# The shared expert's passes moved by one group, and most matmuls with ones replaced by sums on VectorE

## The chip, the core and the metric

The kernel runs on one NeuronCore of a Trainium2 chip. The core has TensorE (PE in the profile; its weight loads are listed apart as PEld), VectorE (DVE), ScalarE (ACT), GpSimd (POOL) and SyncE (SP), which issues most transfers. TensorE writes its results into PSUM, eight banks of 128 x 512 float32; everything else lies in SBUF. The engines run their own instruction streams in order and meet at semaphores. The metric is the device time of one execution in microseconds (us), as a median of several runs; less is better.

## What is computed

A transformer block in float32 on 8 x 256 tokens of width 512: attention on a context, then a mixture of experts with a shared expert. Attention is over channels: q is one batch of the normalised x as heads of 32 channels, so each head has 512 queries and 512 keys.

```
x = x + attn(layernorm(x), ctx, ctx, lens)
    attn: s = SCALE * log(len);  p = softmax(s * q^T k, over keys);  out = p v
x = x + moe(layernorm(x))
    moe:  logits = xt @ gate_w;  top 2 of 8 experts, at most CAP tokens each
          h = gelu(buf @ w1[e] + b1);  y = h @ w2[e] + b2 + gelu(buf @ wd[e]) @ wu[e]
          sh = gelu(xt @ sw1 + sb1) @ sw2 + sb2 + gelu(xt @ swd) @ swu
          out = routed + 0.2 * sh
```

## The kernel before

**Tiling.** The 2048 rows of x are 16 groups of 128 rows (`GROUPS`). A group of attention is 128 channels, that is 4 heads (`GH`), and 512 keys in 4 blocks (`QT`), so 16 units of 128 keys x 512 queries (`UNITS`). For each unit there is a `score` (the product with the queries in the partitions, whose row maximum VectorE takes, L1431 and L1116) and an `exp` (the product with the keys in the partitions, L1463, and the exponential on ScalarE, L913, into one of `NPH` = 8 float32 buffers `prob`). The four exponentials of a block of keys then go through `values`: four matmuls with the values (L1482, k = 1) and four matmuls with a matrix of ones (`ones_f`, k = 0), which add up the probabilities over the keys; each of the four heads has its own 32 columns of the array. Both are float32, and accumulate over the four blocks of a group in two PSUM banks: 2 and 3 for odd groups, 4 and 5 for even ones. Then `average` (four reciprocals `den`, `attn`, `resid`) and `norm2` on VectorE close the group; `tokens` turns the rows (L1494), makes the gate's logits (L1502) and the bf16 parts `xth` and `xtl` that the shared expert reads.

**The shared expert.** Its products are made from bf16 parts in three terms. A pass `p` covers 256 rows, two groups, 8 passes in all: `shared_up` is the low-rank product (L1513), and 16 blocks `up` of 12 matmuls with 256 columns (L1526), each followed by a GELU and a copy on ScalarE (L947, L952) and a subtraction on VectorE (L1233). `shared_down` is, for each of the pass's two groups, 16 steps of 3 matmuls (L1543). Their results go out as `y`.

**Order.** Nothing schedules at run time. `work_order()` writes one list of units by hand, and each engine's program walks that list and takes the units it has a part in. A generator is a stream of units; `one_of(streams, n)` takes the next n of the first stream. Two groups make a window `w`: `open_window(w)` closes the last group of the window before beside the downs of pass w-2; `scores_and_up(w)` runs the ups of pass w-1 beside the scores of the window; `exponentials_and_down(w)` runs the exponentials of groups 2w and 2w+1, with 16 down steps of pass w-1, one at every second exponential. Scores and exponentials share the PSUM banks 0 and 1, used in turns; the first 8 scores (`EARLY`) of an even group run earlier in banks 4 and 5, in turns. A score or exponential waits until the last user of its bank has been read.

**After attention** come `open_window(8)`, the ups of pass 7 with the rest of the routing beside them, the downs of pass 7 with the first expert's weights and gathered rows arriving beside them, and then the eight experts (from L1606 on), 756 of the 1480 us. In window 0 GpSimd also makes the low parts of the shared expert's weights (`w_lo`, L819), in quarters that `split_quarter` starts; the last of the float32 quarters lies in `late_stage`.

## Time and profile before

| | us |
|---|---|
| median of three runs | 1480.55 (1477.87 to 1480.86) |
| the profiled execution | 1481.66 |
| its span in the trace | 1479.8 |
| PE busy | 1398.7 (95%) |
| DVE, ACT, POOL busy | 783.7 (53%), 700.5 (47%), 223.9 (15%) |

The span is what the trace covers, 1.9 us less than the profiled execution's time. Busy times of PE overlap with the end of the next matmul, so what a step costs is read from the distance between starts. A row of the timeline gives the start, the length, the engine, the line, what is written and read, how many instructions were merged (x8 is four float32 matmuls, each recorded as two), and in brackets the idle time before it and who ended it. The releaser is inferred.

### The profile page before, as it was taken

To read this page: it belongs to the slowest core of one execution; us is meant where nothing else is said; L and a number is where in the kernel's file an instruction comes from. 1 tells how busy PE (TensorE), PEld (TensorE's weight loads), DVE (VectorE), ACT (ScalarE), POOL (GpSimd) and SP (SyncE) were. 2 spreads that over 40 slices of the span, in tenths; PEclk is the share of its full clock that TensorE was granted. 3 is DMA by queue.
4 is the path that set the end of the run, shared out by engine and by line. 5 is a ranking of instruction groups with operands and counts; after the bars stand their busy time and mean duration, and the time that the engine had idled before them with its cause. 6 is when DMAs were issued, how large, how long until landed. Compare 5 with 4: busy or idle time off the path is not lost.

```text
span 1479.8 us, 27501 instructions
## 1 busy us (share of the span) xinstructions
PE 1398.7 (95%) x11521; PEld 982.8 (66%) x11592; DVE 783.7 (53%) x1263; ACT 700.5 (47%) x1039; POOL 223.9 (15%) x219
## 2 busy tenths in 40 slices
PE   5778999999999999999999999999999999999996
PEld 1154453727264453627588888998888888888884
DVE  6875766647564756755561643616345273451620
ACT  4737373654647373753543534435344453433511
POOL 4620000000000000063200302112021120210202
PEclk9989999999999999999999999999999999999998
DMA  9412212131222212213822634526354263441402
GB/s 287 164 43 73 72 38 78 29 93 50 86 58 72 72 51 57 81 17 63 287 86 88 172 107 131 132 91 174 94 142 131 89 160 104 136 127 59 97 1 36
DMA packets 93213, 145.44 MB, mean 98 GB/s; under 512 B 15529, under 2 KB 36153, under 8 KB 93090
## 3 DMA queue, kind: packets, MB, share of 16 engines
q1 hardware_dynamic: 80802, 118.47, 24.8%
q0 software_dynamic: 12288, 25.21, 10.1%
q8 instruction: 92, 1.51, 0.4%
q14 instruction: 31, 0.25, 0.1%
HBM read 109.47 MB, written 34.15 MB: 97 GB/s over the span
## 4 chain that ended last, share of the span: by engine, by line
PE 74%; issue 12%; DVE 5%; ACT 3%; POOL 3%; DMA 2%; POOLq 0%; SPq 0%; ACTq 0%; another core or an unknown queue 0%; DVEq 0%
PE banks L1618 23%; PE banks L1643 23%; PE banks L1526 9%; PE banks L1543 5%; PE banks L1431 3%; PE banks L1482 3%; POOL slot_table L845 1%; PE banks L1580 1%; PE banks L1658 1%; PE banks L1513 1%; ACT hidden L913 1%; DVE rowmax L1116 1%; PE banks L1502 1%; PE banks L1463 1%; DMA split_parts<-hidden 1%
## 5 line engine op out<-in xcount | busy, mean ns | idle before, releaser
L1643 PE MATMUL banks<-hidden,w2h 128*128 128x0 bf16 x2048 | 324.5, 276 | 0.0
L1643 PEld LDWEIGHTS banks<-hidden,w2h 128*128 128x128 bf16 x2048 | 198.3, 98 | 29.3
L913 ACT ACTIVATE hidden<-banks,scales 128x512 f32<-128x512 f32 x256 | 163.7, 685 | 91.8 <-PE banks L1463 76.2
L1643 PE MATMUL banks<-hidden,w2l 128*128 128x0 bf16 x1024 | 198.5, 276 | 0.0
L1116 DVE TENSOR_REDUCE rowmax<-banks 128x1 f32<-128x512 f32 x256 | 170.1, 681 | 39.0 <-PE banks L1431 38.4
L1004 ACT ACTIVATE hf<-banks,b1cols 128x640 f32<-128x640 f32 x128 | 101.7, 794 | 180.3 <-PE banks L1618 165.2
L1249 DVE TENSOR_TENSOR w1l<-stage,w1h 128x2048 bf16<-128x2048 f32 x32 | 73.3, 2292 | 198.7 <-ACT w1h L978 198.7
L1543 PE MATMUL banks<-w2h,hidden 128*128 128x512 bf16 x499 | 174.8, 379 | 1.0 <-issue 0.2
L1618 PE MATMUL banks<-etl,w1h 128*128 128x0 bf16 x1024 | 136.8, 277 | 0.0
L1618 PE MATMUL banks<-eth,w1h 128*128 128x0 bf16 x1024 | 136.7, 276 | 0.0
L1618 PE MATMUL banks<-eth,w1l 128*128 128x0 bf16 x1024 | 136.1, 276 | 0.0
L1010 ACT ACTIVATE yT<-banks 128x640 f32<-128x640 f32 x32 | 22.5, 704 | 192.4 <-PE banks L1643 192.4
L1431 PE MATMUL banks<-KS,QS 96*128 96x512 bf16 x240 | 94.0, 400 | 17.6 <-DVE rowmax L1116 10.2
L1618 PEld LDWEIGHTS banks<-etl,w1h 128*128 128x128 bf16 x1024 | 100.3, 98 | 15.7
L1618 PEld LDWEIGHTS banks<-eth,w1l 128*128 128x128 bf16 x1024 | 100.0, 98 | 15.4
L1643 PEld LDWEIGHTS banks<-hidden,w2l 128*128 128x128 bf16 x1024 | 99.9, 98 | 15.2
L1618 PEld LDWEIGHTS banks<-eth,w1h 128*128 128x128 bf16 x1024 | 99.4, 98 | 15.6
L1242 DVE TENSOR_TENSOR hidden<-hf,hidden 128x640 bf16<-128x640 f32 x128 | 105.7, 826 | 4.4
L1463 PEld LDWEIGHTS banks<-QS,KS 128*128 128x128 bf16 x256 | 20.3, 98 | 129.8 <-issue 64.3
L1240 DVE CAST hidden<-hf 128x640 bf16<-128x640 f32 x128 | 63.3, 494 | 78.3 <-ACT hf L1004 78.2
L1463 PE MATMUL banks<-QS,KS 128*128 128x512 bf16 x224 | 80.5, 395 | 24.4 <-ACT hidden L913 17.5
L861 POOL DMA_INDIRECT xg<-normed_rows,slots x40 | 41.3, 1032 | 372.0 <-PE banks L1580 355.6
(181 smaller groups left out, 2012.9 us busy)
## 6 DMA issues: line engine op xcount, KB each, us to landing
stage<-in_L_ffn_w SPq DMA_DIRECT2D x64, 1024.0 KB, 5.3
split_parts<-hidden SPq DMA_DIRECT2D x16, 512.0 KB, 2.9
QS<-split_parts SPq DMA_DIRECT2D x48, 128.0 KB, 2.5
KS<-split_parts SPq DMA_DIRECT2D x48, 128.0 KB, 2.8
xin<-in_x SPq DMA_DIRECT2D x16, 256.0 KB, 2.8
cin<-in_ctx SPq DMA_DIRECT2D x16, 256.0 KB, 2.9
out_rows<-xin SPq DMA_DIRECT2D x16, 256.0 KB, 2.0
normed_rows<-x2r SPq DMA_DIRECT2D x16, 256.0 KB, 2.0
```

Of the source, the lines that this page charges most:

```text
L913: ac.activation(prob[n % NPH], bank(score_bank[unit]), ACT.Exp, scale=scales[:, g // 2:g // 2 + 1]).then_inc(s_exp, 1)
L1004: ac.activation(by_half(hf[n % 2][:, :]), PB[:, b0:b0 + 2, 0:CAP].rearrange("p j (c r) -> p j c r", r=HP), ACT.Gelu, bias=b1cols[:, e * FB ...
L1116: dv.reduce_max(rowmax[g % 2][:, i:i + 1], bank(score_bank[unit]), X_AXIS).then_inc(s_max, 1)
L1240: link(dv.tensor_copy(hh[:, fb, :], hf[n % 2][:, :]))
L1242: dv.tensor_tensor(hl[:, fb, :], hf[n % 2][:, :], hh[:, fb, :], ALU.subtract).then_inc(s_hl, 1)
L1249: dv.tensor_tensor(lo, stage[j % NST][:, :].rearrange("p (a w) -> p a w", w=512), hi, ALU.subtract).then_inc(s_wlo, 1)
L1431: mm(bank(score_bank[unit]), QS[s][0:96, h, t * P:t * P + P], KS[s][0:96, h, :], start=True, stop=True).then_inc(s_score, 1)
L1463: mm(bank(score_bank[unit]), KS[s][:, h, t * P:t * P + P], QS[s][:, h, :], start=True, stop=True).then_inc(s_st, 1)
L1526: issued = mm(bank(b)[:, 0:PASS], weights[:, kb, f0:f0 + P], data[:, kb, :], start=n == 1, stop=n == 3 * KB)
L1543: issued = mm(bank(b_down), a[:, fb, cols], w[:, fb, :], start=False, stop=(fb, k) == (FB - 1, 2))
L1618: issued = mm(half_of(bank(b0 + j)).shape_from_register(bank_cols(e, j)), weights[:, kb, f0:f0 + P], half_of(data[:, kb, :], j).shape_from ...
L1643: issued = mm(half_of(bank(b0 + j)).shape_from_register(bank_cols(e, j)), w[:, fb, rows], half_of(a[:, fb, :], j).shape_from_register(slot ...
```

## The change

**Passes.** `FIRST = [0, 1, 3, ..., 15, 16]` makes nine passes: pass 0 is group 0 alone, pass 8 group 15 alone, and the seven between them are pairs (1,2), (3,4) to (13,14). The ups of a single group have 128 columns. A window is now `exponentials_and_down(w)` and then `up_pass(w)`. The ups of pass w need groups 2w-1 and 2w, the latter closed beside the exponentials of group 2w+1; group 2w+1 is closed beside the ups. All 32 down steps of pass w-1 lie beside the 32 exponentials. The scores move too: of an even group 8 run beside the exponentials before it and 8 beside the ups; of an odd group the first 8 beside the ups and the last 8 (`LATE`) beside the exponentials of the even group. The 8 early ones all use bank 4, the 8 late ones bank 3, so each of them waits for the maximum of the one before.

**Sums.** For groups 2 to 15 VectorE adds the probabilities of the first three blocks of keys: four additions a group, 128 x 1024 float32 each, into `prob_sum` (the old `late_stage`). The step `ones` then makes eight matmuls with ones, four on `prob_sum` and four on the last block, in place of sixteen. A `prob` buffer is free when the values and the addition have read it; ScalarE waits for that.

```diff
@@ work_order
-    def value_step(n):
-        g, t = divmod(n, QT)
-        for k in range(2):
+    def value_step(g, t):
+        for k in range(2) if g < 2 else (1,):
             add("values", g, t, k)
-            yield
+        if g >= 2 and t == QT - 1:
+            add("ones", g)
...
     def exponentials_and_down(w):
-        downs = [shared_down(w - 1, 0)] if w else []
+        downs = [shared_down(w - 1, c) for c in range(len(groups_of(w - 1)))] if w else []
+        last = w == WINDOWS - 1
         for k, g in enumerate((2 * w, 2 * w + 1)):
...
-                side = [average(g - 1), norm2(g - 1), rows2(g - 1)]
...
+                side = [average(g - 1), norm2(g - 1), tokens(g - 1), rows2(g - 1)]
+                if not last:
+                    score = scores((g + 1) * UNITS, (g + 1) * UNITS + EARLY)
+            else:
+                side = [] if last else [prepare(g + 2), prepare(g + 3)]
+                score = scores((g + 1) * UNITS + (UNITS - LATE if w else 4), (g + 2) * UNITS)
+            for i in range(UNITS):
+                if w:
+                    ready_sums(g * UNITS + i - 1)
+                    if i % 2 and GH <= i < 3 * GH:
+                        sums.append((g * UNITS + i, (g, i // GH, i % GH // 2)))
+                add("exp", g, i)
+                if k == 0 or i >= UNITS - EARLY:
+                    next(score, None)
...
-                if i % 2:
-                    one_of(downs)
+                one_of(downs)
...
+    def up_pass(w):
+        a, b = 2 * w, 2 * w + 1
...
+        score, rows = (next_scores(), max_rows(a + 2)) if more else (iter(()), iter(()))
+        chain = [average(b), norm2(b), tokens(b), rows2(b)]
+        for n, _ in enumerate(shared_up(w)):
+            if n >= 1:
+                next(score, None)
+                if n <= EARLY // 2:
+                    next(score, None)
+            if n == 1:
+                value_step(b, QT - 1)
...
+            if n >= 2:
+                one_of(chain, 2)
+            if not more and n >= 12:
+                one_of(placed, 2)
+                if not chain:
+                    one_of(routing, 3)
...
-    routing = [route(1)]
-    for n, _ in enumerate(shared_up(7)):
-        one_of(routing, 4 if n < 5 else 2 if n == 5 else 0 if n == 6 else 6)
+    for _ in shared_up(PASSES - 1):
+        one_of(routing, 2)
@@ banks
                 if unit[0] == "score" and i < EARLY and g % 2 == 0 and g:
-                    score_bank[unit] = 5 - i % 2
-                    if i >= 2:
-                        score_before[unit] = ("score", g, i - 2)
+                    score_bank[unit] = 4
+                    if i:
+                        score_before[unit] = ("score", g, i - 1)
+                elif unit[0] == "score" and i >= UNITS - LATE and g % 2 and g > 1:
+                    score_bank[unit] = 3
+                    if i > UNITS - LATE:
+                        score_before[unit] = ("score", g, i - 1)
@@ ScalarE, exp
+                    if n >= 2 * UNITS + NPH:
+                        was_g, was_i = divmod(n - NPH, UNITS)
+                        if was_i // GH < QT - 1:
+                            act.wait_ge(s_sum, sum_no(was_g, was_i // GH, was_i % GH // 2))
+                        else:
+                            act.wait_ge(s_ones, was_g - 1)
@@ VectorE
+                elif kind == "sum":
+                    _, g, t, j = unit
+                    pairs = slice(2 * j * L, 2 * j * L + 2 * L)
+                    dve.wait_ge(s_exp, g * UNITS + t * GH + 2 * j + 2)
...
+                    dv.tensor_tensor(prob_sum[:, pairs], prob_pairs[j] if t == 1 else prob_sum[:, pairs],
+                                     prob_pairs[t % 2 * 2 + j], ALU.add).then_inc(s_sum, 1)
@@ TensorE
+                elif kind == "ones":
+                    g = unit[1]
+                    pe.wait_ge(s_sum, sum_no(g, QT - 2, 1))
+                    last = g * UNITS + (QT - 1) * GH
+                    for k in range(2):
+                        for h in range(GH):
+                            issued = mm(bank(3 if g % 2 else 5)[HD * h:HD * h + HD, :], ones_f[:, :],
+                                        prob[(last + h) % NPH] if k else prob_sum[:, h * L:h * L + L], start=k == 0, stop=k == 1)
```

**On TensorE, at the hand-over from group 4 to group 5** (window 2; QS1 and KS1 hold group 5's operands, VT0 group 4's values, VT1 group 5's). Before:

```order
L1463 MATMUL banks<-QS1_62,KS1_66 128x512 [waits s_exp,s_row] x2
L1543 MATMUL banks<-w2h,hidden 128x512 [waits s_hl]
L1543 MATMUL banks<-w2l,hidden 128x512
L1543 MATMUL banks<-w2h,hidden 128x512
L1482 MATMUL banks<-hidden,VT0_69 32x512 x4
L1463 MATMUL banks<-QS1_62,KS1_66 128x512 [waits s_exp] x2
L1543 MATMUL banks<-w2h,hidden 128x512 [waits s_hl]
L1543 MATMUL banks<-w2l,hidden 128x512
L1543 MATMUL banks<-w2h,hidden 128x512
L1482 MATMUL banks<-hidden,ones_f 32x512 [waits s_row,s_logit,s_vtc,s_exp]
L1482 MATMUL banks<-hidden,ones_f 32x512 x3
```

And now:

```order
L1502 MATMUL banks<-QS1_62,KS1_66 128x512 [waits s_exp,s_row]
L1592 MATMUL banks<-w2h,hidden 128x512
L1592 MATMUL banks<-w2l,hidden 128x512
L1592 MATMUL banks<-w2h,hidden 128x512
L1521 MATMUL banks<-hidden,VT0_69 32x512 [waits s_exp]
L1521 MATMUL banks<-hidden,VT0_69 32x512 x3
L1532 MATMUL banks<-late_stage_71,ones_f 32x512 [waits s_sum]
L1532 MATMUL banks<-late_stage_71,ones_f 32x512 x3
L1532 MATMUL banks<-hidden,ones_f 32x512 x4
L1502 MATMUL banks<-QS1_62,KS1_66 128x512 [waits s_exp,s_row]
```

One exponential, one down step (three matmuls) alternate now, where two exponentials came in a row; the ones of a whole group stand together behind the values of its last block.

**On VectorE, beside the exponentials of group 5** (xin0 is group 4, whose average is taken; rowmax0 belongs to the early scores of group 6). Before:

```order
L1133 RECIPROCAL rden_75<-banks 128x128 [waits s_out,s_pv]
L1133 RECIPROCAL rden_75<-banks 128x128 x3
L1137 TENSOR_TENSOR rden_75<-banks,rden_75 128x512 [waits s_den]
L1142 TENSOR_TENSOR xin0_54<-xin0_54,rden_75 128x512 [waits s_attn]
L1063 BN_STATS stat_81<-xin0_54 128x6 [waits s_out]
L1068 BN_AGGR mv_82<-stat_81 128x2 [waits s_dve]
L1073 TENSOR_SCALAR mv_82<-mv_82 128x1 [waits s_dve]
L1116 TENSOR_REDUCE rowmax0_72<-banks 128x1 [waits s_score]
L1148 TENSOR_SCALAR x2_0_76<-xin0_54,mv_82 128x512 [waits s_x2t,s_rstd2]
```

And now, from BN_AGGR on:

```order
L1086 BN_AGGR mv_82<-stat_81 128x2 [waits s_dve]
L1155 TENSOR_TENSOR late_stage_71<-hidden 128x1024 [waits s_ones,s_exp]
L1091 TENSOR_SCALAR mv_82<-mv_82 128x1 [waits s_dve]
L1155 TENSOR_TENSOR late_stage_71<-hidden 128x1024 [waits s_exp]
L1134 TENSOR_REDUCE rowmax0_72<-banks 128x1 [waits s_score]
L1181 TENSOR_SCALAR x2_0_76<-xin0_54,mv_82 128x512 [waits s_x2t,s_rstd2]
L1134 TENSOR_REDUCE rowmax0_72<-banks 128x1 [waits s_score]
L1155 TENSOR_TENSOR late_stage_71<-late_stage_71,hidden 128x1024 [waits s_sum,s_exp]
L1134 TENSOR_REDUCE rowmax0_72<-banks 128x1 [waits s_score] x2
L1202 CAST xth0_50<-x2t_80 128x4x128 [waits s_up,s_x2tc]
L1208 TENSOR_TENSOR xtl0_52<-x2t_80,xth0_50 128x4x128 [waits s_dve]
L1155 TENSOR_TENSOR late_stage_71<-late_stage_71,hidden 128x1024 [waits s_sum,s_exp]
```

The four additions stand among the closing of group 4 and the maxima of group 6, and the making of xth and xtl has moved in.

## Rows read from the trace of the kernel before

**Rows 1.** Busy time by stretch: start:end, us, PE, PEld, DVE, ACT, POOL, PEclk, DMA, GB/s.

```profile
0.00:75.40 75.40, 49.76 (x258) 13.46 (x266) 56.79 (x94) 44.86 (x58) 42.64 (x48) 0.98 0.68 221
75.40:125.20 49.80, 39.17 (x296) 28.19 (x290) 37.06 (x68) 21.80 (x43) 10.88 (x10) 0.90 0.09 32
125.20:165.60 40.40, 37.53 (x230) 10.31 (x235) 20.37 (x38) 25.86 (x41) 2.73 (x4) 1.00 0.27 82
...
248.30:289.90 41.60, 41.49 (x322) 30.73 (x323) 30.30 (x60) 20.25 (x41) 1.54 (x2) 1.00 0.19 49
289.90:331.00 41.10, 37.49 (x231) 10.39 (x235) 20.93 (x39) 26.40 (x42) 2.53 (x4) 1.00 0.28 79
...
621.10:661.00 39.90, 36.70 (x232) 10.65 (x237) 19.51 (x60) 25.42 (x41) 19.14 (x20) 1.00 0.05 14
661.00:696.80 35.80, 33.99 (x272) 26.78 (x273) 23.34 (x78) 13.26 (x24) 16.45 (x17) 1.00 0.26 31
696.80:723.70 26.90, 23.61 (x139) 11.85 (x146) 10.41 (x8) 13.96 (x17) 7.92 (x8) 1.00 0.94 299
```

**Rows 2.** Waits of PE from 248.33 to 331.02 us: in total, times, longest.

```profile
PE banks L1463 <- ACT hidden L913: 2.0, 4, 1.2
PE banks L1463 <- DVE rowmax L1116: 0.6, 1, 0.6
PE banks L1431 <- DVE rowmax L1116: 0.6, 1, 0.6
```

**Rows 3.** Timeline of PE: one step with ones alone, and one behind values.

```profile
295.82 0.38 PE L1543 MATMUL banks<-w2h,hidden 128*128 128x512 bf16 x1
296.13 1.06 PE L1482 MATMUL banks<-hidden,ones_f 128*32 128x512 f32 x8
297.13 0.61 PE L1463 MATMUL banks<-QS,KS 128*128 128x512 bf16 x2
...
327.62 1.07 PE L1482 MATMUL banks<-hidden,VT 128*32 128x512 f32 x8
328.50 1.04 PE L1482 MATMUL banks<-hidden,ones_f 128*32 128x512 f32 x8
```

**Rows 4.** Timeline of PE: two ups' first terms, and eight 128-column matmuls.

```profile
266.64 0.60 PE L1526 MATMUL banks<-xth,w1h 128*128 128x256 bf16 x4
...
268.17 0.60 PE L1526 MATMUL banks<-xth,w1h 128*128 128x256 bf16 x4
...
713.00 0.62 PE L1580 MATMUL banks<-identb,xg 128*128 128x128 bf16 x8 [0.93 <-DMA xg<-normed_rows,slots]
713.46 0.38 PE L1543 MATMUL banks<-w2h,hidden 128*128 128x512 bf16 x1
```

**Rows 5.** Groups of VectorE by shape, whole span: busy us, mean ns, idle before.

```profile
L1116 DVE TENSOR_REDUCE rowmax<-banks 128x1 f32<-128x512 f32 x256 | 170.1, 681 | 39.0 <-PE banks L1431 38.4
...
L1249 DVE TENSOR_TENSOR w1l<-stage,w1h 128x2048 bf16<-128x2048 f32 x32 | 73.3, 2292 | 198.7 <-ACT w1h L978 198.7
...
L1142 DVE TENSOR_TENSOR xin<-xin,rden 128x512 f32<-128x512 f32 x16 | 11.1, 692 | 0.5
...
L1169 DVE CAST xth<-x2t 128x512 bf16<-128x512 f32 x16 | 7.7, 484 | 13.3 <-ACT x2t L921 13.3
```

**Rows 6.** Timeline of VectorE: the closing of an even group, its first and last rows.

```profile
313.10 3.39 DVE L1133 RECIPROCAL rden<-banks 128x128 f32<-128x128 f32 x4 [9.64 <-PE banks L1482]
...
321.27 0.68 DVE L1160 TENSOR_TENSOR x2r<-x,x2r 128x512 bf16<-128x512 f32 x1
```

**Rows 7.** Timeline of PE where window 0 passes into window 1.

```profile
84.90 1.11 PE L1494 MATMUL banks<-ident,x 128*128 128x128 f32 x4 [4.33 <-DVE x L1148]
86.70 1.87 PE L1502 MATMUL banks<-gate,x2t 128*128 128x8 f32 x8 [0.69 <-ACT x2t L921]
```

**Rows 8.** Timeline: VectorE's last step of the routing, and PE's first of the experts.

```profile
688.50 0.17 DVE L1346 COPY entry<-weight 128x4 f32<-128x4 f32 x1
...
723.66 0.46 PE L1606 MATMUL banks<-eth,wdh 128*32 128x160 bf16 x16 [2.17 <-ACT etl L987]
```

More of the change, by code:

```diff
@@ L204, in scores_and_up @@
-    def scores_and_up(w, late):
-        a = 2 * w
-        def late_scores():
-            for _ in late:
-                yield
-            if w == 1:
-                add("parts", a)
-        score = itertools.chain(late_scores(), scores((a + 1) * UNITS, (a + 2) * UNITS))
-        rows = max_rows(a)
-        for n, _ in enumerate(shared_up(w - 1)):
-            if n >= (6 if w == 1 else 3):
-                next(rows, None)
-            next(score, None)
-            if w == 1 and n < 8:
-                next(score, None)
-            if w == 1 and n == 9:
-                add("b2_parts")
-                add("wu", E)
-        for _ in score:
-            pass
-        add("parts", a + 1)
+    sums = []
@@ L228, in exponentials_and_down, with ready_sums @@
+    def ready_sums(done):
+        while sums and sums[0][0] <= done:
+            add("sum", *sums.pop(0)[1])
     def exponentials_and_down(w):
[L229 removed]
+        downs = [shared_down(w - 1, c) for c in range(len(groups_of(w - 1)))] if w else []
+        last = w == WINDOWS - 1
         for k, g in enumerate((2 * w, 2 * w + 1)):
[L231 removed]
+            score, rows = iter(()), max_rows(g + 1)
             if k == 1:
[L233 to L256 removed]
@@ new lines, in exponentials_and_down @@
+                side = [average(g - 1), norm2(g - 1), tokens(g - 1), rows2(g - 1)]
[12 more added lines that the diff above has]
+                    next(score, None)
+                if k == 0 and w:
+                    if i == LATE + 1:
+                        add("parts", g + 1)
+                    elif i > LATE + 1:
+                        next(rows, None)
+                if w == 0:
+                    if k * UNITS + i in QUARTERS:
+                        split_quarter(2 + QUARTERS.index(k * UNITS + i))
+                    else:
+                        low_piece()
+                    if k == 1 and i == 2:
+                        add("wd", E)
+                    if k == 1 and i == UNITS - 5:
+                        add("fills", 1)
+                if i >= 2 * k:
+                    one_of(side, 2)
+                if last:
@@ L269, in exponentials_and_down, with next_scores @@
             if k == 0 and w == 0:
                 add("parts", 1)
-                for _ in rows:
-                    pass
-            while side:
-                one_of(side)
+            for _ in rows if k == 0 else ():
+                pass
+            one_of(side, 99)
         one_of(downs, 99)
+    def up_pass(w):
+        a, b = 2 * w, 2 * w + 1
+        more = w < WINDOWS - 1
+        def next_scores():
+            for _ in scores((a + 2) * UNITS + EARLY, (a + 3) * UNITS):
+                yield
+            add("parts", a + 2)
+            for _ in scores((a + 3) * UNITS, (a + 4) * UNITS - LATE):
+                yield
+        score, rows = (next_scores(), max_rows(a + 2)) if more else (iter(()), iter(()))
[7 more added lines that the diff above has]
+                value_step(b, QT - 1)
+            if more and n in (2, 3):
+                add("turn_v", a + n)
+                if a + 4 < GROUPS and n == 3:
+                    add("load", a + 4)
+                    add("c_load", a + 4)
+            if n >= 7:
+                next(rows, None)
+            if w == 0:
+                if n % 2:
+                    low_piece()
+                if n == 7:
+                    add("b2_parts")
+                    add("wu", E)
+            if n >= 2:
[4 more added lines that the diff above has]
+                    one_of(routing, 3)
+        one_of(chain, 99)
+        if a + 5 < GROUPS:
+            add("load", a + 5)
+            add("c_load", a + 5)
+        for _ in score:
+            pass
+        for _ in rows:
+            pass
@@ L369, in first_weights, with last_downs @@
             add("e_split", q)
-    def last_down():
-        for c in range(GPP):
-            yield from shared_down(7, c)
+    def last_downs():
+        for p in range(PASSES - 2, PASSES):
+            for c in range(len(groups_of(p))):
+                yield from shared_down(p, c)
     add("experts")
@@ L377, in work_order @@
     turning = turn_slots(0)
[L378 to L379 removed]
+    for i, _ in enumerate(beside(last_downs(), first_weights())):
+        if i >= 32:
             next(turning, None)
```

197 lines of the change are left out of this document (75 added, 122 removed).

## The prediction, made before the changed kernel was run

> **What bounds the kernel now.** I read the busy times by stretch first, then the waits of TensorE, then the timeline. In a steady window, from 248.3 to 331.0 us, TensorE is busy 41.49 of 41.60 us beside the ups and 37.49 of 41.10 beside the exponentials [rows 1]. The window takes 82.7 us, and windows 2 to 6 have the same period. TensorE stands still for 3.7 us of it: 2.0 for ScalarE at the first exponentials, the rest mostly for row maxima [rows 2]. VectorE is busy 30.30 and 20.93 us, 51.2 in all [rows 1], and waits 9.6 us for the last values before it can close a group [rows 6]. So TensorE's own work is the bound, and VectorE has 31 us to spare in each window. The first 125 us are different: TensorE is busy 49.76 of 75.40 and 39.17 of 49.80 us, the latter at a granted clock of 0.90 [rows 1], because the last group of window 0 has to be closed before the first ups can start.
>
> **What is removed.** A step of four matmuls with ones that stands alone starts 0.31 us behind the last down matmul, 0.10 more than that matmul needs, and holds TensorE until 297.13: 1.10 us. Behind a step of values it costs 328.50 - 327.62 = 0.88 us [rows 3]. A window of two groups has eight such steps now, seven alone and one behind values: 7 x 1.10 + 0.88 = 8.6 us. After the change each group has two, both behind values: 4 x 0.88 = 3.5 us. That is 5.1 us a window, and 35.7 us over the seven windows with additions. All of it is TensorE time, so all of it lies on the path.
>
> **What the single groups add.** An up of 256 columns has a period of 1.53 us with one 512-column matmul (0.22) in it, so it costs 1.31 us [rows 4]. An up of 128 columns does not occur. The nearest row has eight bf16 matmuls of 128 columns with a weight load each in 0.46 us, 0.058 each [rows 4]; twelve take 0.69 us. With the low-rank product counted as a seventeenth block, two passes of one group cost 2 x 17 x 0.69 = 23.5 us against 17 x 1.31 = 22.3 for one of two: 1.2 us more. If the columns brought nothing it would be 22 us more; the row of the same shape decides for 1.2.
>
> **What VectorE gets.** An addition of 1024 float32 elements is not in the trace. The two-input rows are 692 ns for 512 elements and 2292 ns for 2048 [rows 5]; between them 1024 elements take 1.23 us, with 0.69 as the lower and 2.29 as the upper bound. Eight a window are 9.8 us, so VectorE has 61 us of work to TensorE's 79.0 - 5.1 = 73.9. In total it fits. What matters is where it stands. Beside the exponentials of an odd group VectorE now has: the closing of the group before (8.9 us from the first reciprocal to the end, two maxima within [rows 6]), eight maxima at about 0.6 apart, four additions, and xth and xtl: 18 to 19 us, and the closing cannot begin before that group's ones are done, 4.6 us into the half window. TensorE has 23.1 us of work there (16 exponentials 3.5, 16 down steps 10.4, four steps of values 4.4, ones 1.8, eight scores 1.7, turn and gate 1.3).
>
> **The new waits.** The early scores now follow each other in one bank, so the score at step i+1 waits for the maximum of step i, and that stands in VectorE's queue behind an addition. I went through the half window step by step with the durations above. TensorE reaches the second early score at 12.3 us; its maximum before ends at 13.8, as two additions (2.3 us) have gone in ahead: a wait of 1.5. Later additions cost 0.6 and 0.5. That gives 2.6 us of waiting in this half. Queued behind a waiting score are the down step, the values and the next exponential, and ScalarE waits for that. In the other half (late scores, two groups prepared, four additions) the same walk gives 1.2 us at the last late score, 0.2 before it, and 0.7 at the start, where 2.0 us of waiting for ScalarE [rows 2] shrink because two scores and two down steps now stand before the third exponential. Beside the ups it gives about 0.8. Together 5.5 us against 3.7 now.
>
> A steady window is then 73.9 + 5.5 = 79.4, say 79.2 us, **3.5 us less than now**.
>
> **The stretches, against 723.7 us at the experts' start now.** (1) To the last exponential of group 1: 75.4 now; the closing of group 0 gets xth and xtl (0.48 and 0.69 us [rows 5]) and the early scores are chained: 77. (2) Where 49.8 us lie now between that and window 1's exponentials [rows 1], 17 blocks of 0.69, 16 scores, values and group 1's closing take TensorE 20 us; VectorE has about 29 us (16 maxima 9.6, 16 subtractions 5, closing 9.6, low parts of b2 and wu 3.4, the rest 1.2) and starts its closing late: 30.5. (3) Window 1's exponentials, 40.4 us now [rows 1], get all 16 down steps in the first half (22 us); the second has none and is VectorE's 21.5: 43.5. (4) The first full ups: 31.8, the sum of 22.3, 3.5, 2.9, 0.9, 1.2 and 0.3 for rows, and 0.7 of waiting. (5) Five windows of 79.2: 396. So far 578.8. (6) The last exponentials: 39.9 us now with 16 of 32 down steps inside [rows 1]; 42.5. (7) Ups of pass 7 without scores, with two changes of ScalarE's table for the routing: 28.5. (8) Ups of pass 8: 11.7 of TensorE, but routing and parts on VectorE come to 0.9 a block: 13.5. (9) Three groups of downs, 31.6, where two were; five turns, 2.3; the last wait for ScalarE, 2.17 now [rows 8], 1.4: 35.3. The routing's last step is 24.5 us ahead of the first turned rows now [rows 4, 8]; then it has about 24 us of ups and downs to hide in, so at most 1 us is left of it. Sum 698.6, against 723.7: **25 us less**. The experts' 756 us are not touched.
>
> 1481.66 - 25 = 1456.6 for a profiled execution; that is 1.1 above the median of the runs shown, so 1456 for the median.
>
> As a check from the other side: work removed 35.7 - 1.2 = 34.5; idle time and slow clock of the first 165 us change little, since what the ups of pass 0 no longer wait for comes back as waiting for VectorE in (2) and (3), about 9 us gained less 10; the steady windows lose 9 of it again.
>
> **A rule weighed.** TensorE waited 4.33 us before the turn at 84.90; the eight small gate matmuls behind it took 1.87 us, and the mean clock of the stretch is 0.90 [rows 1, 7]: the lower of the two levels, 1.2 GHz, for part of it. The Trainium skill ("TensorE: Matmul & The Clock Gate", Part 1) says that the array is throttled by default and that activity releases it. By that rule stretches (2) and (3), where TensorE has 20 of 30 and 13 of 21 us of work, could stay at 1.2 GHz. The single waits that I expect there are under 2 us, against the 4.33 of the row, so I do not count on it.
>
> **Rivals.**
> - *VectorE is not felt.* If its lead at each seam absorbs the additions, waits stay near 2 us a window: 76 us, 16 less in (5), 1440. For it: 31 us to spare [rows 1]. Against: the single bank, which ties every score to VectorE's place in the queue. 0.14.
> - *VectorE is felt more.* Each seam starts with VectorE a few us behind, the additions and 0.9-us reciprocals fall ahead of scores: 8 to 9 us of waiting a window, 82.5: 1472. 0.15.
> - *The clock.* If TensorE runs (2) and the second half of (3) at 1.2 GHz, its work there doubles to 40 and 26 us, above VectorE's 30.5 and 21.5: 14 us more, 1470. 0.07.
> - *Slower than before.* Every addition delays the score behind it by its full 1.2 us through the one-bank chain, as does its wait on the exponential: 8 x 1.2 on top of 3.7 is 13.3 us a window where I take 5.5; over (3) and five windows that is 6 x 7.8 = 47 us more, so 1503. An addition costs TensorE 0.3 us in my walk ((5.5 - 3.7 + 0.6) / 8, with the 0.6 of the row maximum that goes); the 25 us are gone when it costs 25 / 48 = 0.5 us more, so the point is about 0.8 us each. Against: the additions come after exponentials that are already done, and TensorE has 1.1 us or more of other work at each step. 0.04.
>
> **The numbers.** 0.60 for the forecast, whose own range is 1447 to 1466. The rivals are 0.14, 0.15, 0.07 and 0.04. The range 1438 to 1474 leaves out the slower case, and the outer ends of the others. About 0.2% is what a measurement of this kernel can tell from no change, so 1477.6 to 1483.5 is no change: faster 0.93, same 0.03, slower 0.04.
>
> **What the profile after would show.** The matmuls with ones fall from 64 steps to 36, at 0.88 us apart in pairs. The additions have a mean near 1.23 us, 56 of them. A steady window has a period of 79 us. In TensorE's waits the row maximum has grown past ScalarE, at early and late scores. From the last exponential of group 1 to the first of group 2 it is 30 us. The experts start near 699 us. I am wrong if the period is under 77 or over 82, if an addition takes 1.5 us or more, or if the experts' 756 us move.

## The result, and the profile after

| | us |
|---|---|
| before, median of 8 runs beside it | 1479.81 (1477.34 to 1481.70) |
| after, median of 8 runs | 1494.29 (1493.18 to 1498.30) |
| ratio | 1.0104, 95% interval 1.0091 to 1.0116 |
| profiled execution after | 1491.47, span 1489.6 |
| predicted | 1456, range 1438 to 1474 |

The kernel became 1.0% slower where 1.6% faster was forecast, and lies outside the range. The experts' part takes 1489.6 - 734.85 = 754.8 us (756.1 before): the difference lies ahead of it. The experts start at 734.85, not at 698.6. By the stretches of the prediction:

| stretch | predicted | measured | miss |
|---|---|---|---|
| (1), (2) to window 1's exponentials | 107.5 | 108.3 | +0.8 |
| (3) exponentials of window 1 | 43.5 | 48.7 | +5.2 |
| (4) first full ups | 31.8 | 36.8 | +5.0 |
| (5) five windows | 396.0 | 414.3 | +18.3 |
| (6) last exponentials | 42.5 | 49.1 | +6.6 |
| (7) to (9) | 77.3 | 77.7 | +0.4 |

One thing has to be known to read the traces. Some matmul records are missing, and in the changed kernel, from window 1 on, one of them is that of a window's first exponential. In window 4 ScalarE takes three exponentials in a row from 361.91, but TensorE has two records for them:

```profile
359.04 0.60 PE L1574 MATMUL banks<-xth,w1l 128*128 128x256 bf16 x4
359.69 0.38 PE L1470 MATMUL banks<-KS,QS 96*128 96x512 bf16 x1
...
360.77 0.38 PE L1502 MATMUL banks<-QS,KS 128*128 128x512 bf16 x1
...
362.74 0.38 PE L1502 MATMUL banks<-QS,KS 128*128 128x512 bf16 x1
```

```profile
361.91 1.93 ACT L929 ACTIVATE hidden<-banks,scales 128x512 f32<-128x512 f32 x3
```

The first one fits in the 0.2 us between the last up, whose last term ends at 359.48, and the late score at 359.69. The table counts a window from there, 1.3 us ahead of the first recorded exponential; the rows below are cut at the recorded one.

The busy times by stretch after, which answer to [rows 1] (start:end, us, PE, PEld, DVE, ACT, POOL, PEclk, DMA, GB/s):

```profile
156.90:195.10 38.20, 35.60 (x287) 26.57 (x286) 25.24 (x52) 20.19 (x42) 0.66 (x1) 0.94 0.11 35
324.80:360.80 36.00, 33.41 (x287) 24.97 (x286) 24.74 (x52) 20.77 (x43) 1.53 (x2) 1.00 0.18 45
360.80:407.60 46.80, 42.74 (x237) 15.46 (x240) 33.99 (x56) 27.06 (x41) 3.44 (x4) 1.00 0.29 80
609.40:657.20 47.80, 41.09 (x232) 15.05 (x235) 31.55 (x75) 25.91 (x40) 21.10 (x20) 1.00 0.24 66
```

A steady window is the second and third row together: 82.9 us, of which PE is busy 76.2. Before it was 82.7 with 79.0. So TensorE did lose work, at least 2.8 us a window, and stands still for as much more. (It is more than 2.8: a lone matmul is listed as 0.39 us where it takes 0.22 in a row, so waits count in part as busy time. A kernel below with the same matmuls and few waits is busy 74.9.) The waits of PE in that window, 324.77 to 407.63 us (total, times, longest), beside [rows 2]:

```profile
PE banks L1470 <- DVE rowmax L1134: 5.4, 9, 1.2
PE banks L1540 <- DVE x L1181: 0.8, 1, 0.8
PE banks L1592 <- ACT hidden L929: 0.2, 1, 0.2
```

The wait for ScalarE is down to 0.2 us, and nearly all that is left is for VectorE. VectorE's own groups by shape say that nothing was mispriced there (busy us, mean ns, idle before):

```profile
L1155 DVE TENSOR_TENSOR late_stage<-late_stage,hidden 128x1024 f32<-128x1024 f32 x28 | 34.2, 1220 | 4.0 <-ACT hidden L929 4.0
L1155 DVE TENSOR_TENSOR late_stage<-hidden 128x1024 f32<-128x1024 f32 x28 | 33.8, 1212 | 0.0
```

Where the time goes is seen best where two scores follow one up. The timeline of PE, and under it that of VectorE in the same microseconds:

```profile
334.19 0.39 PE L1470 MATMUL banks<-KS,QS 96*128 96x512 bf16 x1
334.79 0.39 PE L1470 MATMUL banks<-KS,QS 96*128 96x512 bf16 x1 [0.21 <-DVE rowmax L1134]
...
337.33 0.39 PE L1470 MATMUL banks<-KS,QS 96*128 96x512 bf16 x1 [0.41 <-DVE rowmax L1134]
337.93 0.39 PE L1470 MATMUL banks<-KS,QS 96*128 96x512 bf16 x1 [0.21 <-DVE rowmax L1134]
...
340.57 0.38 PE L1470 MATMUL banks<-KS,QS 96*128 96x512 bf16 x1 [0.94 <-DVE rowmax L1134]
...
348.35 0.66 PE L1540 MATMUL banks<-ident,x 128*128 128x128 f32 x4 [0.78 <-DVE x L1181]
```

```profile
334.65 1.76 DVE L1166 RECIPROCAL rden<-banks 128x128 f32<-128x128 f32 x2
336.32 0.36 DVE L1262 TENSOR_TENSOR hidden<-hf,hidden 128x256 bf16<-128x256 f32 x1
336.60 1.28 DVE L1134 TENSOR_REDUCE rowmax<-banks 128x1 f32<-128x512 f32 x2
337.79 1.76 DVE L1166 RECIPROCAL rden<-banks 128x128 f32<-128x128 f32 x2
339.47 0.36 DVE L1262 TENSOR_TENSOR hidden<-hf,hidden 128x256 bf16<-128x256 f32 x1
339.75 1.28 DVE L1134 TENSOR_REDUCE rowmax<-banks 128x1 f32<-128x512 f32 x2
```

One step of VectorE here is two reciprocals, a subtraction and two maxima, without a gap between them: 336.60 to 339.75, 3.15 us. TensorE's step is one up and two scores, 1.31 + 0.43 = 1.74 us, 2.18 where a block of the context is turned in it. So TensorE runs at VectorE's pace for as long as the steps are double, and the whole stretch is still only 69% busy on VectorE (24.74 of 36.00). The idle time in brackets counts from the modelled end of the matmul before; by the distance between starts each such wait costs 0.17 us more (0.60 - 0.22 = 0.38 where 0.21 is listed). So the last two of the four double steps and the score right behind them cost 0.38 + 0.57 + 0.38 + 1.09 = 2.4 us, and the turn of the closed group's rows at 348.35 costs 0.95.

Beside the exponentials it is an addition together with the single bank. VectorE in window 4, at the second early score of a group, and TensorE:

```profile
392.29 1.21 DVE L1155 TENSOR_TENSOR late_stage<-hidden 128x1024 f32<-128x1024 f32 x1
393.41 0.15 DVE L1091 TENSOR_SCALAR mv<-mv 128x1 f32<-128x1 f32 x1
393.47 1.22 DVE L1155 TENSOR_TENSOR late_stage<-hidden 128x1024 f32<-128x1024 f32 x1
394.60 0.69 DVE L1134 TENSOR_REDUCE rowmax<-banks 128x1 f32<-128x512 f32 x1
```

```profile
392.90 0.38 PE L1470 MATMUL banks<-KS,QS 96*128 96x512 bf16 x1
...
395.35 0.39 PE L1470 MATMUL banks<-KS,QS 96*128 96x512 bf16 x1 [1.20 <-DVE rowmax L1134]
```

The first early score is written at 392.90; its maximum waits behind two additions until 394.60; the next score, in the same bank, starts at 395.35.

Window 1 shows the clock. TensorE has used up its 16 down steps, waits, and then works slowly (timeline of PE, then busy time of the stretch):

```profile
143.14 0.61 PE L1470 MATMUL banks<-KS,QS 96*128 96x512 bf16 x1 [4.11 <-DVE rowmax L1134]
...
144.63 1.94 PE L1521 MATMUL banks<-hidden,VT 128*32 128x512 f32 x8
...
152.84 1.94 PE L1521 MATMUL banks<-hidden,VT 128*32 128x512 f32 x8
```

```profile
140.00:156.90 16.90, 10.81 (x41) 3.42 (x42) 11.90 (x19) 5.87 (x9) 1.46 (x1) 0.62 0.15 48
```

Values take 1.94 us where they take 1.06 elsewhere, and the granted clock of these 17 us is 0.62. It is at the lower level, 1.2 GHz, from 140.8 to 147.6, and again from 151.0 to 161.2, 17 us in all; each time it falls while TensorE waits (4.11 us, and 2.12 us up to 152.30), and between the two it is at the upper one:

```profile
140.80:147.60 6.80, 4.46 (x16) 1.31 (x16) 4.58 (x8) 2.31 (x4) 1.46 (x1) 0.50 0.00 1
147.60:151.00 3.40, 2.11 (x13) 1.29 (x12) 2.88 (x5) 2.15 (x4) 0.00 (x0) 1.00 0.02 5
151.00:161.20 10.20, 8.54 (x34) 4.42 (x35) 5.03 (x10) 3.08 (x5) 0.00 (x0) 0.50 0.17 51
```

### The profile page after: what moved, and what is told of

The parts are those of the page before. It is cut to its first block, busy times and chain, and to the rows that moved or that the text cites. A ratio compares the mean times of both kernels' runs of the same rounds, so it can differ in the third digit from the quotient of the medians.

```text
span 1489.6 us, 27637 instructions
## 1 busy us (share of the span) xinstructions
PE 1382.1 (93%) x11514; PEld 984.4 (66%) x11572; DVE 833.6 (56%) x1337; ACT 716.8 (48%) x1072; POOL 234.9 (16%) x219
## 4 chain that ended last, share of the span: by engine, by line
PE 75%; DVE 15%; issue 3%; ACT 3%; POOL 1%; DMA 1%; POOLq 0%; SPq 0%; DVEq 0%; another core or an unknown queue 0%; ACTq 0%
PE banks L1667 23%; PE banks L1692 23%; PE banks L1574 9%; PE banks L1592 6%; DVE rowmax L1134 5%; PE banks L1521 3%; DVE rden L1166 3%; PE banks L1470 3%; DVE late_stage L1155 2%; PE banks L1502 2%; PE banks L1532 2%; PE banks L1629 1%; PE banks L1707 1%; ACT hidden L929 1%; ACT hf L965 1%
## 5 line engine op out<-in xcount | busy, mean ns | idle before, releaser
L929 ACT ACTIVATE hidden<-banks,scales 128x512 f32<-128x512 f32 x256 | 171.2, 686 | 140.5 <-PE banks L1502 130.5
L1592 PE MATMUL banks<-w2h,hidden 128*128 128x512 bf16 x496 | 181.5, 379 | 1.4 <-ACT hidden L929 1.1
L1470 PE MATMUL banks<-KS,QS 96*128 96x512 bf16 x240 | 94.0, 403 | 52.8 <-DVE rowmax L1134 46.9
L965 ACT ACTIVATE hf<-banks,sb1cols 128x256 f32<-128x256 f32 (+1 forms) x144 | 64.8, 450 | 110.5 <-PE banks L1574 110.0
L871 POOL DMA_INDIRECT xg<-normed_rows,slots x40 | 45.3, 1133 | 367.1 <-PE banks L1629 351.2
L1502 PE MATMUL banks<-QS,KS 128*128 128x512 bf16 x232 | 89.6, 391 | 8.6 <-ACT hidden L929 5.5
```

The lines of the kernel that those rows point to most:

```text
L929: ac.activation(prob[n % NPH], bank(score_bank[unit]), ACT.Exp, scale=scales[:, g // 2:g // 2 + 1]).then_inc(s_exp, 1)
L965: ac.activation(h_out, bank(b)[:, 0:w], ACT.Gelu, bias=sb1cols[:, fb:fb + 1]).then_inc(s_gelu, 1)
L1470: mm(bank(score_bank[unit]), QS[s][0:96, h, t * P:t * P + P], KS[s][0:96, h, :], start=True, stop=True).then_inc(s_score, 1)
L1502: mm(bank(score_bank[unit]), KS[s][:, h, t * P:t * P + P], QS[s][:, h, :], start=True, stop=True).then_inc(s_st, 1)
L1592: issued = mm(bank(b_down), a[:, fb, cols], w[:, fb, :], start=False, stop=(fb, k) == (FB - 1, 2))
```

## The experiments

All periods are means of the five windows from window 2's first exponential to window 7's, in one profiled execution of each kernel; 82.69 before, 82.86 after. "Ups" is the stretch from the low-rank product to the next exponential, "exponentials" the rest. In the changed kernel, and in the runs with the shift alone, with short additions and with two banks, the record of that exponential is missing, and the ups are counted to the end of the last up: 34.7 us after, where the recorded exponential gives 36.0. The expectations below use 36.0 and 46.9 for what is 34.7 and 48.2 here. Two theories stood at the start. (Q): the additions stand in VectorE's queue ahead of maxima, and TensorE pays for them. (A): the waits come from the arrangement of the scores, with additions or without.

**Shift alone.** `value_step` with `for k in range(2)` for all groups, no `ones` and no `sum` units, and the waits on them gone.

> The passes moved by one group and the new places of the scores, but all groups with their sixteen matmuls with ones in four steps, and no additions on VectorE. Two theories on the window of 82.9 us. (Q) The additions in VectorE's queue delay the row maxima, and TensorE waits for those about 8 us a window. Without additions the waits fall to 3 us, the ones bring back 5, so the window is 82.9 - 5 + 5 = 83 us and the kernel takes about 1494. (A) The waits come from the arrangement itself: eight scores beside each group's exponentials, one after each exponential and all in one bank, behind the closing or preparing of groups on VectorE. Then the 8 us stay, the ones come on top: 88 us a window and 1494 + 35 = 1529 us.

1491.61 us (1486.39 to 1493.14), ratio 1.0072 (1.0045 to 1.0099); period 83.30. By the numbers given, that is (Q): the waits fall, to 2.6 us for maxima and 0.8 before the turn in a window, as the ones come back. But it is also the first surprise: the shift by itself, which adds only 1.2 us of work, is 0.7% slower than before. And what is left is (A): five of its waits in a window lie beside the ups, where no addition stands, and they are those of the changed kernel (0.21, 0.41, 0.21, 0.93, and 0.78 before the turn).

**Sums alone.** The order of before; `ones` and `sum` units, semaphores and waits as in the changed kernel.

```diff
-        for k in range(2):
+        for k in range(2) if g < 2 else (1,):
             add("values", g, t, k)
             yield
+        if g >= 2 and t == QT - 1:
+            add("ones", g)
+            yield
```

> The kernel before, with its passes and its places of the scores, and only the sums: four additions a group on VectorE at the same places as in the changed kernel, and eight matmuls with ones a group in place of sixteen. Expected by (Q), additions delay the maxima wherever they stand beside early scores: the 5.1 us a window saved come back as waiting, 1475 to 1485 us. By (A), VectorE has room in this order (it waits 9.6 us for the last values), and most of the saving stays: 4 to 5 us a window over 7 windows, 1448 to 1455 us.

1510.00 us (1508.64 to 1512.99), ratio 1.0202 (1.0183 to 1.0221); period 86.24. Worse than both theories said. A part of it is the clock. Of its five windows only one has it at 1.00 throughout, and takes 84.94 us; the other four take 86.1 to 87.2, and each has 6.8 us at the lower level. Two of them (columns as above):

```profile
301.05:385.99 84.94, 76.19 (x520) 40.51 (x527) 59.83 (x106) 46.70 (x84) 4.98 (x6) 1.00 0.22 63
385.99:472.08 86.09, 78.83 (x520) 41.03 (x527) 59.82 (x106) 46.70 (x84) 4.98 (x6) 0.96 0.23 62
```

Timeline of its PE in the first of the two, at the start of an even group and at the early scores:

```profile
303.52 0.38 PE L1503 MATMUL banks<-QS,KS 128*128 128x512 bf16 x1 [1.23 <-ACT hidden L938]
...
310.07 0.39 PE L1503 MATMUL banks<-QS,KS 128*128 128x512 bf16 x1 [0.93 <-ACT hidden L938]
...
312.72 0.39 PE L1503 MATMUL banks<-QS,KS 128*128 128x512 bf16 x1 [0.62 <-ACT hidden L938]
...
332.15 0.39 PE L1471 MATMUL banks<-KS,QS 96*128 96x512 bf16 x1 [1.55 <-DVE rowmax L1141]
...
333.67 0.39 PE L1471 MATMUL banks<-KS,QS 96*128 96x512 bf16 x1 [0.91 <-DVE rowmax L1141]
...
336.00 0.39 PE L1471 MATMUL banks<-KS,QS 96*128 96x512 bf16 x1 [1.08 <-DVE rowmax L1141]
```

In that window TensorE waits 4.0 us for ScalarE at exponentials, seven times, where [rows 2] has 2.0 and four: steps of ones that stood between two exponentials have gone, and they gave ScalarE time (3.1 us of the 4.0 stay with the additions cut short, below). The waits of 0.9 to 1.6 at the early scores, which have two banks here, are VectorE's additions and closing.

**Additions cut short, in both orders.**

```diff
-  dv.tensor_tensor(prob_sum[:, pairs], ..., prob_pairs[t % 2 * 2 + j], ALU.add)
+  tiny = slice(2 * j * L, 2 * j * L + 8)
+  dv.tensor_tensor(prob_sum[:, tiny], ..., prob_pairs[t % 2 * 2 + j][:, 0:8], ALU.add)
```

> The changed kernel with every addition cut to 8 columns of each pair (the semaphores and the order stay), and with the first four of the eight matmuls with ones reading the last block's probabilities instead of the sum: the denominators are wrong, and the experts' part may differ with the routing, so the window's period and the experts' start are to be read, not the total. (Q): the 8 additions of 1.2 us leave VectorE's queue, TensorE's waits for maxima fall from 7.9 to 3 us, and the window takes 78 us. (A): waits stay, 81 to 82.9 us.

> The sums in the order of before, with every addition cut to 8 columns of each pair and the first four matmuls with ones on the last block's probabilities (wrong denominators; to be read in the window, not in the total). The run with the sums alone had windows of 85 to 87 us against 82.7 before, although TensorE had 5 us less to do. If the time of the additions is what delays maxima and buffers, the window falls to 79 us or less, 6 to 8 under the run with the sums alone. If it is the chain itself (exponential, addition, free buffer, next exponential) with its hand-overs, it stays above 82.

On the changed kernel: period 79.91, so the additions' time costs TensorE 2.95 us a window, 0.37 us each of their 1.22 (a short one still takes 0.16); experts' start 713.0 against 734.9. On the sums alone: period 81.90. That is 4.3 less than the mean, but 3.0 less than the window at full clock: 0.38 us an addition, the same as in the changed kernel. Each of the two was executed once. Neither reaches what (Q) said, 78 and 79, and neither stays where (A) had it. Waits of PE in one window of the first, 314.96 to 394.88 us:

```profile
PE banks L1471 <- DVE rowmax L1134: 2.7, 6, 0.9
PE banks L1541 <- DVE x L1182: 0.8, 1, 0.8
```

Four of the six waits for maxima are the same beside the ups as in the changed kernel, to the hundredth (0.21, 0.41, 0.21, 0.94), and so is the turn. (Q) holds beside the exponentials, (A) beside the ups.

**Two banks** for the scores beside exponentials. Bank 3 is free there, since the sums are now written only at a group's end.

```diff
-                    score_bank[unit] = 4
-                    if i:
-                        score_before[unit] = ("score", g, i - 1)
+                    score_bank[unit] = 3 if i % 2 and g > 2 else 4
+                    if i > (g > 2):
+                        score_before[unit] = ("score", g, i - 1 - (g > 2))
...
-                    score_bank[unit] = 3
+                    score_bank[unit] = 2 if i % 2 else 3
...
```

> The changed kernel with two banks for the scores that run beside exponentials: the late eight alternate between banks 3 and 2, the early eight of groups 4 and up between 4 and 3, so each waits for the maximum of the score before the last. If the single bank is what turns VectorE's place in the queue into waits, a score gets one more step (1.1 us) of slack: of the waits of 0.5 to 1.4 us in a window, 5.3 us in all beside the exponentials, about 4 go: 79 us a window, 1494 - 7 x 4 = 1466 us. If VectorE is simply late by more than a step, or the exponentials' own chain is what waits, it changes under 1 us a window: 1488 to 1494 us.

1478.20 us (1475.93 to 1479.28), ratio 0.9985 (0.9974 to 0.9996); period 80.25. The ups stay at 34.7, the exponentials fall from 48.15 to 45.55: 2.6 of the 4 us expected. The full additions stand in VectorE's queue here, so a second bank alone takes away nearly what cutting them short did (2.95). The longest wait left there is no longer for a bank but for the closed group's rows:

```profile
384.01 0.66 PE L1544 MATMUL banks<-ident,x 128*128 128x128 f32 x4 [1.43 <-DVE x L1181]
```

**Two edits of order on top of it**: one score beside every up, and the turn two places later.

```diff
                 next(score, None)
-                if n <= EARLY // 2:
-                    next(score, None)
...
-            if n >= 7:
+            if n >= 10:
                 next(rows, None)
```

```diff
     def tokens(g):
         yield
         yield
+        yield
+        yield
         add("turn", g)
```

> Two banks as in the run with two banks, and beside the ups one score at every step in place of two at steps 1 to 4 (the rows of the maxima follow from step 10). In every kernel with moved passes, with additions or without, TensorE loses 2.4 us a window at the four double steps (distances 0.38, 0.57, 0.38, 1.09 over the bare matmul) and 0.95 before the turn. If the double scores ask more of VectorE than a step holds, those 2.4 us go: the stretch of ups falls from 36.0 to 33.6 us, the window from 80.3 to 77.9, the kernel from 1478 to about 1463. If the closing of the odd group keeps VectorE late whatever the pace (theory of throughput), the waits move to later steps and it stays within 0.5 us a window, 1475 to 1480.

> Two banks as in the run with two banks, and only the turn of the closed group's rows, with its gate and parts, two places later in the chain of closing. TensorE waits 1.0 us beside the ups and 1.6 us beside the exponentials for the rows from VectorE. If one step is enough, both go: 80.3 - 2.5 = 77.8 us a window, 1478 - 17 = 1461 us. If the stretch is bound by VectorE behind it, the waits come back at the next score: 1473 to 1479.

> Both edits of the two runs before it: if they add up, 75.4 us a window, 1478 - 15 - 17 = 1446 us; if VectorE's throughput is the bound beside the ups (24.7 us busy of 36.0 in the changed kernel), still over 1465.

One score: 1469.93 us (1465.47 to 1477.29), ratio 0.9930 (0.9902 to 0.9958), period 78.75 where 77.9 was expected: 1.5 of the 2.4 us. Smaller waits came instead, 0.18 and 0.56 at two single scores and 0.51 for the last maximum before a window's first exponential.

Turn later: 1452.50 us (1451.08 to 1454.85), ratio 0.9800 (0.9784 to 0.9816), period 77.62, 2.6 less, as expected: 1.0 beside the ups, 1.6 beside the exponentials. The total is 8.5 us better than expected, since the first windows gain as well: window 2 starts 8.9 us earlier. With two banks alone TensorE waits 3.99 us before the turn of window 1, and the clock is at the lower level for 13.7 us. With the turn later the longest wait there is 1.54 us, and the clock is low for 3.4 us.

Both: **1446.35 us** (1444.26 to 1452.28), ratio 0.9770 (0.9749 to 0.9792). The total is as expected by luck: the period is 76.48 where 75.4 was expected, and the first windows bring 9.0 us that were not. Waits of its PE in a window, 332.57 to 409.05 us, and its two stretches:

```profile
PE banks L1472 <- DVE rowmax L1134: 0.7, 2, 0.6
PE banks L1504 <- DVE rowmax L1134: 0.5, 1, 0.5
PE banks L1486 <- DVE MS L1143: 0.2, 1, 0.2
```

```profile
332.60:375.80 43.20, 42.98 (x247) 16.78 (x248) 34.34 (x57) 27.39 (x42) 3.44 (x4) 1.00 0.31 90
375.80:409.10 33.30, 31.96 (x282) 24.37 (x281) 23.97 (x50) 20.19 (x42) 1.53 (x2) 1.00 0.17 42
```

VectorE does here what it does in the changed kernel (58.3 and 58.7 us a window), and TensorE waits 1.4 us for it, not 6.2.

**The orders with the single banks**, to see whether the causes add up.

> The changed kernel with its single banks, and only the two edits of order: one score beside each up, and the turn two places later. Beside the ups the changed kernel loses 3.4 us a window to them (2.4 at double scores, 1.0 at the turn), beside the exponentials 0.2. If the three causes are separate and add up, the stretch of ups falls from 36.0 to 33.3 us as with two banks, the exponentials stay near 46.9, the window is 80.2 and the kernel 1494 - 18 = 1476 us. If the single bank is the root and the rest only follows it, the window stays over 82 and the kernel over 1488.

1467.31 us (1465.97 to 1468.48), ratio 0.9915 (0.9900 to 0.9930); period 79.92, ups 33.3, exponentials 46.6. In the window the causes nearly add up: the two orders give 2.94 with single banks and 3.77 with two; two banks give 2.6 without the orders and 3.4 with them. But of the 2.94 only 1.4 lie beside the ups (34.7 to 33.3), where all was expected, and 1.5 beside the exponentials. The total is 9 us better than expected: window 2 starts 8.4 us earlier than in the changed kernel.

**No sums, with the orders repaired.**

> No sums: the moved passes with all matmuls with ones (the early scores stay in one bank, since the other takes the sums of the odd group; the late ones have two), one score an up and the turn later. It tells what the sums are worth once their waits are gone. TensorE has 4 more steps of 0.88 us a window here than in the repaired kernel of 1446: if the additions are hidden now, it takes 1446 + 7 x 3.5 = 1470 us; if the additions still cost 2.9 us a window as in the changed kernel, 1446 + 7 x 0.6 = 1450.

1462.10 us (1461.15 to 1464.40), ratio 0.9879 (0.9864 to 0.9894); period 79.87, against 76.48 with the sums: the additions are hidden now and the sums are worth 3.4 us a window. (The early scores have one bank here and two there, but TensorE's waits in a window come to 1.2 us, against 1.4 there.) Before the repair they were worth 83.30 - 82.86 = 0.4. The total is 16 us, not 24: at window 2's start the kernel with sums is 2.7 us ahead (179.62 against 182.35), the five windows bring 17, and from window 7's start to the experts it gains nothing (125.6 against 124.6 us), since the wait at the placing comes there instead.

**Window 1 and the placing.** First `if w != 1 or i % 2:` ahead of the down step, then also 12 places in `route(0)` before `place`.

> The kernel with two banks and both edits of order (1446 us), and in window 1 the 16 down steps of pass 0 at every second exponential instead of all in the first half. In the second half TensorE has 6.2 of 10 us of work and waits for ScalarE and VectorE, in the changed kernel up to 4.1 us at a time with matmuls at 0.43 us apart behind it. If the idle time is the lack of work, 39.9 us for this stretch fall to 36 to 37, 1442 to 1443 us. If VectorE's closing of group 2 is what the stretch waits for, it stays at 39 to 40 and 1446.

> As the spread downs, and in the last window the placing matmuls come three exponentials later. TensorE waits 3.85 us for VectorE's routing there, in every kernel with two banks. If that is the whole of the delay, 3.5 to 4 us go: 4 us under the run with the spread downs. If VectorE is behind by throughput, under 1.

Spread downs: 1447.32 us (1444.08 to 1451.95), ratio 0.9774 (0.9759 to 0.9789): no gain. The exponentials of window 1 take 41.2 us, not 36, so the lack of work was not what held them; what does is not shown. With the placing later: **1443.87 us** (1442.58 to 1447.23), ratio 0.9755 (0.9742 to 0.9768). In the trace the last window's exponentials fall from 49.3 to 43.9 us, more than expected, but from there to the experts it takes 83.6 us where the spread downs took 81.8: TensorE then waits 3.37 us for the gathered rows (2.78 there), and the clock falls for 6.8 us (3.4 there). In the kernel at 1446 that part took 77.5 with no such wait; a single execution of each does not tell whether the order or chance makes it. The two medians differ by 3.5 us with intervals that overlap. It is the fastest kernel here, with the one at 1446 within the noise.

## Why the prediction was wrong

- **Removed matmuls with ones**: as counted, 36 steps. Two together are 0.85 us apart in the timeline:

```profile
328.80 1.04 PE L1532 MATMUL banks<-late_stage,ones_f 128*32 128x512 f32 x8
329.65 1.04 PE L1532 MATMUL banks<-hidden,ones_f 128*32 128x512 f32 x8
```

  The saving of 5.1 us a window was too much. The same order with and without the sums, both repaired, differs by 3.4, four steps of 0.85. Seven of the steps counted at 1.10 carried 0.2 us of gaps, 1.5 us in all, and the moved order, in which every step of ones stands behind values, should have won them back without the sums. It did not: in the repaired kernel without sums PE is busy 78.5 us a window, against 79.0 before. Similar gaps came back elsewhere.
- **Single groups**: right. Four matmuls of 128 columns follow each other in 0.22 us; stretches (7) to (9) came within 0.4 us in all.
- **An addition**: 1.22 us measured, 1.23 predicted. Its cost to TensorE was taken as 0.3 us and is 0.37.
- **The new waits: the step that failed.** "Beside the ups it gives about 0.8." It is 3.4: 2.4 at the double scores, 1.0 at the turn. I walked through the two halves with exponentials, where the additions are. They take 48.2 us, where I had 79.2 - 31.8 = 47.4. The stretch without additions I only summed: 31 us of VectorE to spare in a window. That is an average, and in the double steps it was 3.15 us of VectorE to 1.74 of TensorE. The ups of 31.8, which stand in every window, are 34.7 (359.5 - 324.8). So 2.9 of the 3.7 us that (5) misses in a window are here, and 0.8 beside the exponentials. In (4) and (5) together this step is some 17 of the 36 us by which the experts start late. Three runs bear it out: the same waits stand there with no addition in the kernel, and with short ones, and the two edits of order alone bring the changed kernel from 1494 to 1467.
- **(6)** was mis-summed: 39.9 now plus 16 down steps of 0.65 less some 5.9 us of ones is 44.4, not 42.5, and the turn and the gate of group 14, which lie there now, add 1.3. The kernel with short additions takes 46.0 there; the rest of the 49.1 is waiting, longest before the placing (1.91 us) and the turn (1.83).
- **The clock** came as the rival had it, but for 17 us in (3) and the start of (4), and for 6.8 us in (2), where it was 10.2 before. I dismissed it because I expected single waits under 2 us. The second score beside group 3 waited 4.11, and in (2) the turn at 100.14 waited 4.21, behind the low parts of b2 and wu in VectorE's queue. The price is about 2 us in (4), the half of the 4.3 us up to 161.2, which with 2.7 of waits is nearly its whole miss of 5.0, and a part of the 5.2 in (3) that no run separates. That TensorE is held at the lower level by default and released by activity (the Trainium skill, "TensorE: Matmul & The Clock Gate", Part 1) agrees with the rows of window 1, where the clock falls twice within a wait and rises twice while matmuls run. The length of the longest wait does not settle it: the steady windows of the changed kernel, with waits up to 1.20 us, keep 1.00, but with the sums alone the same wait of 1.55 us before an early score left the clock at 1.00 at 332.15 and found it at the lower level at 417.09.
- **The rival "VectorE is felt more"** gave 82.5 us a window with 8 to 9 us of waiting; 82.9 was measured, with 6.4 us of listed waits, 8.3 by the distance between starts. It came nearest, and it named the reciprocals ahead of scores, which is what stands beside the ups. But it tied them to the additions, and its total of 1472 left out that the ends would lose as well. The slower rival had the direction, with the additions at 1.2 us each: also not what happened. The range was built around one cause, additions; the change also moved scores and a closing, and each of these brought a wait.

Against before, the account is this. At window 2's first exponential the changed kernel is 13.9 us ahead (193.8 against 207.7, both 1.3 and 0.2 ahead of the first one recorded), but it has done one group's ups (17 x 0.67 = 11.4 us), 16 down steps (10.4) and eight scores (1.7) less, 23.5 us: it has lost 9.6 us in windows 0 and 1. The five windows, equal in work but for the ones, cost 0.8 more: 2.8 us of PE's busy time saved in each and 3.0 given back in waiting. From window 7's first exponential to the experts it takes 126.8 us against 102.5, 0.8 more than the work put off. That is 11.2 us, and the experts give back 1.3. So it is slower in its first two windows, where VectorE has the closing, the weights' parts and the double scores together and the clock fell, and no faster in the others. My check from the other side had windows 0 and 1 about even, "about 9 us gained less 10".

## What to carry over

Where work is moved beside other work, compare the two engines step by step in every stretch that changes, not only where something new is added: one step with two scores and two reciprocals cost more here than two additions. What an addition in VectorE's queue cost here depended on the buffers behind it: with a second bank, and the turn placed two places later, the same VectorE work was free. And a change that is slower as it stands can be the better one with its seams mended: 1494 became 1444 with a second bank and a few lines of order.

## What the runs showed of the hardware

- In the order of before, with half of the ones taken away, TensorE waited twice as long for ScalarE's exponentials (4.0 against 2.0 us a window). With the additions cut short it was still 3.1, and the window 81.90, 0.8 us under before for four steps of ones less.
- During a wait of 4.11 us on TensorE, and again during one of 2.12, the clock fell, and matmuls ran at half rate (1.94 against 1.06 us for a step of values): from 140.8 to 147.6 and from 151.0 to 161.2. Between them they ran at the full rate.
- The clock also fell where no wait was longer than 1.55 us: in four of the five windows of the run with the sums alone, for 6.8 us each. They took 86.1 to 87.2 us; the fifth had a wait of 1.55 at the same place, kept the clock and took 84.94. The mean of the five made an addition look dearer (0.54 us) than it is (0.38).
